# Decoding 4-bit weights in four VectorE steps, with ScalarE spreading the bytes and VectorE making the first half's low parts

## The edit

The spread of a byte over the two halves of a word (a copy scaled by 2^9 + 2^21, from the low byte of each word) goes to ScalarE, for each group ahead of its decoding. VectorE's decode has four steps instead of seven: the sign bits by one AND with shift, the magnitude bits by one AND with OR, and the two products with the scale as before. The codes and the scales of a group have a semaphore each. The low parts of the gelu-up products of the first 14 units go from GpSimd to VectorE, between the decode steps of a unit. `wo_hi` shares the memory of `ga_t`, and `dec_a` has two buffers.

```diff
-DECODE_STEPS = 7
+DECODE_STEPS = 4
-POOL_UNITS = 2 * (GROUPS - 1)
-STEPS_AT_START = 8
+STEPS_AT_START = 5
+SPREAD = float((1 << 9) + (1 << 21))
+MAGNITUDE, SIGN = 0x0E000E00, 0x10001000
...
+            def spread(g):
+
+                act.wait_ge(bits_in[g], 16)
+                if g >= 2:
+                    act.wait_ge(spread_used, g - 1)
+                low_bytes = wbuf[:, g, 0, :].bitcast(U8)[:, ::4]
+                act.activation(dec_a[:, g % 2, :], low_bytes, ACT.Copy, scale=SPREAD).then_inc(spread_done, 1)
...
             norm1_out(0)
+            spread(0)
             v_high(0)
             qk_high(0)
+            spread(1)
             norm1_out(1)
             max_rows(0)
             exps(0, 0, HT)
+            spread(2)
             out_high(0)
...
+            spread(3)
             max_rows(1)
...
+                if n % 2 == 0 and 4 <= n // 2 + 3 < GROUPS:
+                    spread(n // 2 + 3)
...
-            for n in range(POOL_UNITS):
-                G = n // 2 + 1
-                if n % 2 == 0 and G > 1:
-                    low_gu(G, G % 2, G)
-                inter_low(pool, n, n % 2, n >= 2)
-                if n % 2 and G > 1:
-                    low_d(G, G % 2, G)
-                if n == 3:
+            for G in range(2, GROUPS):
+                low_gu(G, G % 2, G)
+                low_d(G, G % 2, G)
+                if G == 2:
                     rsqrt(N_LN2 + 1)
...
                     if s == 0:
-                        dve.tensor_scalar(dec_a[:], bits, 0xFF, None, ALU.bitwise_and).then_inc(chain, 1)
+                        dve.tensor_scalar(dec_b[:], dec_a[:, g % 2, :], SIGN, 3, ALU.bitwise_and,
+                                          ALU.logical_shift_left).then_inc(sign_done, 1)
                     elif s == 1:
-                        dve.tensor_scalar(dec_b[:], dec_a[:], 4097.0, None, ALU.mult).then_inc(chain, 1)
+                        dve.wait_ge(sign_done, g + 1)
+                        dve.scalar_tensor_tensor(dec_b[:], dec_a[:, g % 2, :], MAGNITUDE, dec_b[:],
+                                                 ALU.bitwise_and, ALU.bitwise_or).then_inc(spread_used, 1)
                     elif s == 2:
-                        dve.tensor_scalar(dec_a[:], dec_b[:], 0x70007, 9, ALU.bitwise_and,
-                                          ALU.logical_shift_left).then_inc(chain, 1)
-                    elif s == 3:
-                        dve.tensor_scalar(dec_b[:], dec_b[:], 0x80008, 12, ALU.bitwise_and,
-                                          ALU.logical_shift_left).then_inc(chain, 1)
-                    elif s == 4:
-                        dve.tensor_tensor(dec_a[:], dec_a[:], dec_b[:], ALU.bitwise_or).then_inc(chain, 1)
...
-                return STEPS_AT_START + 2 * n if n <= 3 else STEPS_AT_START + 6 + 7 * (n - 3) // 2
+                return STEPS_AT_START + n if n <= 3 else STEPS_AT_START + 3 + 2 * (n - 3)
...
-                elif n >= POOL_UNITS:
-                    if n == POOL_UNITS:
-                        dve.wait_ge(i_lo, n)
-                    inter_low(dve, n, n % 2)
...
-                decode_more(steps_before(n), steps_before(n + 1))
+                half = (steps_before(n) + steps_before(n + 1)) // 2
+                decode_more(steps_before(n), half)
+                inter_low(dve, n, n % 2, n >= 2)
+                decode_more(half, steps_before(n + 1))
```

More of the change, by code:

```diff
@@ L25 @@
 I32 = mybir.dt.int32
+U8 = mybir.dt.uint8
 P = 128
@@ L106, in build_block @@
         wo = sb("wo", [P, D])
-        wo_hi = sb("wo_hi", [P, D], F32R)
+        wo_hi = ga_t[:, 0, :].bitcast(F32R)
         WOS = sb("WOS", [P, OW], F32R)
@@ L138, in build_block @@
         H = sb("H", [P, 2, 2, 2, HALF], F32R)
-        dec_a = sb("dec_a", [P, WORDS], I32)
+        dec_a = sb("dec_a", [P, 2, WORDS], I32)
         dec_b = sb("dec_b", [P, WORDS], I32)
@@ L154, in build_block @@
         wmod_in = [sem("wmod_in0"), sem("wmod_in1")]
-        grp_in = [sem(f"grp_in{g}") for g in range(GROUPS)]
+        bits_in = [sem(f"bits_in{g}") for g in range(GROUPS)]
+        scale_in = [sem(f"scale_in{g}") for g in range(GROUPS)]
+        spread_done = sem("spread_done")
+        spread_used = sem("spread_used")
         out_done = sem("out_done")
@@ L214, in build_block @@
         h_lo = sem("h_lo")
+        sign_done = sem("sign_done")
+        scale_used = sem("scale_used")
         dec_done = sem("dec_done")
@@ L295, in _ @@
             for g in range(GROUPS):
-                sp.dma_start(wbuf[:, g, 0, :].bitcast(I32), packed[g]).then_inc(grp_in[g], 16)
+                sp.dma_start(wbuf[:, g, 0, :].bitcast(I32), packed[g]).then_inc(bits_in[g], 16)
                 sp.dma_start(wbuf[:, g, 1, :],
                              scales[g].unsqueeze(1).to_broadcast([P // REP, REP, WORDS])
-                             ).then_inc(grp_in[g], 16)
+                             ).then_inc(scale_in[g], 16)
             for i in range(0, TILES, 2):
@@ L659, in decode @@
             def decode(g, first=0, last=DECODE_STEPS):
-                bits = wbuf[:, g, 0, :].bitcast(I32)
-                vals = dec_a[:].bitcast(F16).rearrange("p (n e) -> p n e", e=2)
+                vals = dec_b[:].bitcast(F16).rearrange("p (n e) -> p n e", e=2)
                 if first == 0:
-                    dve.wait_ge(grp_in[g], 32)
+                    dve.wait_ge(spread_done, g + 1)
                     if g:
@@ L667, in decode @@
                 for s in range(first, last):
-                    if s:
-                        dve.wait_ge(chain, steps[0])
-                    steps[0] += s < DECODE_STEPS - 1
                     if s == 0:
-                        dve.tensor_scalar(dec_a[:], bits, 0xFF, None, ALU.bitwise_and).then_inc(chain, 1)
+                        dve.tensor_scalar(dec_b[:], dec_a[:, g % 2, :], SIGN, 3, ALU.bitwise_and,
+                                          ALU.logical_shift_left).then_inc(sign_done, 1)
                     elif s == 1:
-                        dve.tensor_scalar(dec_b[:], dec_a[:], 4097.0, None, ALU.mult).then_inc(chain, 1)
+                        dve.wait_ge(sign_done, g + 1)
+                        dve.scalar_tensor_tensor(dec_b[:], dec_a[:, g % 2, :], MAGNITUDE, dec_b[:],
+                                                 ALU.bitwise_and, ALU.bitwise_or).then_inc(spread_used, 1)
                     elif s == 2:
-                        dve.tensor_scalar(dec_a[:], dec_b[:], 0x70007, 9, ALU.bitwise_and,
-                                          ALU.logical_shift_left).then_inc(chain, 1)
-                    elif s == 3:
-                        dve.tensor_scalar(dec_b[:], dec_b[:], 0x80008, 12, ALU.bitwise_and,
-                                          ALU.logical_shift_left).then_inc(chain, 1)
-                    elif s == 4:
-                        dve.tensor_tensor(dec_a[:], dec_a[:], dec_b[:], ALU.bitwise_or).then_inc(chain, 1)
-                    elif s == 5:
+                        dve.wait_ge(spread_used, g + 1)
+                        dve.wait_ge(scale_in[g], 16)
                         dve.scalar_tensor_tensor(wbuf[:, g, 0, :], vals[:, :, 0], FP16_BIAS, wbuf[:, g, 1, :],
-                                                 ALU.mult, ALU.mult).then_inc(chain, 1)
+                                                 ALU.mult, ALU.mult).then_inc(scale_used, 1)
                     else:
+                        dve.wait_ge(scale_used, g + 1)
                         dve.scalar_tensor_tensor(wbuf[:, g, 1, :], vals[:, :, 1], FP16_BIAS, wbuf[:, g, 1, :],
@@ L762, in _ @@
             normc(0)
-            decode(0, 0, 1)
             gamma_beta(0)
-            decode(0, 1, 4)
+            decode(0, 0, 2)
             rotate(0)
@@ L774, in _ @@
             link(dve.tensor_tensor(wo[:], bank(WO_B, D), ga_b[:], ALU.mult))
-            link(dve.tensor_copy(wo_hi[:], wo[:]))
-            dve.scalar_tensor_tensor(WOS[:, 0:D], wo_hi[:].bitcast(F32), cst[:, C_WM:C_WM + 1], wo[:],
+            link(dve.tensor_copy(wo_hi, wo[:]))
+            dve.scalar_tensor_tensor(WOS[:, 0:D], wo_hi.bitcast(F32), cst[:, C_WM:C_WM + 1], wo[:],
                                      ALU.mult, ALU.add).then_inc(wo_ready, 1)
-            decode(0, 4, 5)
+            decode(0, 2, 3)
             row_max(0, 0, HT)
@@ L784, in _ @@
             compress(1)
-            decode(0, 5, 6)
+            decode(0, 3)
             normc(1)
-            decode(0, 6)
             probs_low(dve, 0, 0, 1)
@@ L791, in _ @@
             decode(1, 0, 2)
+            probs_low(dve, 0, 3, HT)
             decode(1, 2, 3)
-            probs_low(dve, 0, 3, HT)
-            decode(1, 3, 5)
             out_stack(0)
@@ L805, in _ @@
             probs_low(dve, 1, 2, 3)
-            decode(1, 5)
+            decode(1, 3)
             full_h0()
@@ L809, in _ @@
             probs_low(dve, 1, 4, 5)
-            decode_more(0, 4)
+            decode_more(0, 3)
             probs_low(dve, 1, 6, 7)
```

(8 more changed lines are left out.)

## The program it belongs to

```python
NVFP4_LUT = jnp.array([0.0, 0.5, 1.0, 1.5, 2.0, 3.0, 4.0, 6.0,
                       0.0, -0.5, -1.0, -1.5, -2.0, -3.0, -4.0, -6.0])
low, high = W_packed & 15, W_packed >> 4 & 15
vals = NVFP4_LUT[jnp.stack([low, high], -1).reshape(N, -1)] * scales    # per block of 32
...
gate = jnp.einsum('th,nh->tn', xt, Wg)
up = jnp.einsum('th,nh->tn', xt, Wu)
gelu = jnp.tanh(0.7978845608028654 * (gate + 0.044715 * gate ** 3)) * gate * 0.5 + gate * 0.5
inter = gelu * up
out = jnp.einsum('tn,hn->th', inter, Wd)
```

## Where the time went without the edit

| what | value |
|---|---|
| time, median of 3 runs | 239.03 us (237.35 to 239.88) |
| profiled execution, its span | 236.0 us |
| TensorE matmul busy | 200.2 us (85%) |
| VectorE busy | 162.0 us (69%) |
| ScalarE busy | 84.9 us (36%) |
| GpSimd busy | 105.7 us (45%) |
| VectorE busy from 60 to 140 us | 77.7 of 80 us |
| the seven decode steps, 100 to 140 us, four groups | 9.0 + 5.8 + 5.2 + 4.9 + 3.8 + 2.7 + 1.7 = 33.1 us |
| TensorE waiting for the gelu-up product (line 707), 85 to 175 us | 14.6 us in 8 waits |

### One profiled run, no edit

How to read it: one execution, slowest core, us unless ns; L and a number is a source line. 1 busy time by engine, 2 the same in 40 slices (tenths; PEclk the granted TensorE clock), 3 DMA queues, 4 the chain that set the end, 5 groups by cost and what they waited for, 6 DMA issues and landing times. The chain is left out here.

```text
span 236.0 us, 3087 instructions
## 1 busy us (share of the span) xinstructions
PE 200.2 (85%) x1064; PEld 159.2 (67%) x1064; DVE 162.0 (69%) x265; ACT 84.9 (36%) x143; POOL 105.7 (45%) x78
## 2 busy tenths in 40 slices
PE   7797896997679575977786969997989999999992
PEld 2483584754458355766675858886769888888991
DVE  1676978779799999999999991259583333333334
ACT  2100405151757231415160507743614535525230
POOL 4430418060517563665775928646235256236200
PEclk9979975699999999999999799999999999999997
DMA  6999765200000000000000000000020000000002
GB/s 193 342 288 212 201 202 178 99 3 0 0 0 1 0 3 0 1 0 0 1 3 0 0 0 3 0 0 0 0 92 0 3 0 0 0 0 0 3 0 89
DMA packets 5645, 11.31 MB, mean 48 GB/s; under 512 B 544, under 2 KB 2752, under 8 KB 5632
## 3 DMA queue, kind: packets, MB, share of 16 engines
q1 hardware_dynamic: 5216, 10.82, 15.5%
q10 hardware_dynamic: 416, 0.33, 0.6%
HBM read 10.09 MB, written 1.05 MB: 47 GB/s over the span
## 5 line engine op out<-in xcount | busy, mean ns | idle before, releaser
L853 PE MATMUL ps<-H,WS 128*128 128x512 f32 x384 | 97.2, 397 | 18.9 <-DVE wmod_sb L707 16.7
L853 PEld LDWEIGHTS ps<-H,WS 128*128 128x128 f32 x384 | 69.6, 189 | 36.9 <-DVE wmod_sb L707 21.0
L853 PEld LDWEIGHTS ps<-WS,IS 128*128 128x128 f32 x384 | 50.9, 194 | 4.2 <-issue 2.1
L853 PE MATMUL ps<-WS,IS 128*128 128x256 f32 x384 | 52.2, 287 | 1.5 <-DVE wmod_sb L707 1.3
L404 ACT ACTIVATE IS<-wmod_sb 128x512 fp32r<-128x512 f32 x32 | 20.2, 632 | 85.3 <-DVE wmod_sb L707 52.0
L495 POOL TENSOR_TENSOR WS<-wbuf,WS 128x1024 fp32r<-128x1024 f32 x16 | 40.4, 2526 | 8.9 <-ACT WS L385 8.9
L500 POOL TENSOR_TENSOR WS<-wbuf,WS 128x512 fp32r<-128x512 f32 x16 | 22.9, 1433 | 39.8 <-ACT WS L392 39.8
L707 DVE TENSOR_TENSOR wmod_sb<-ps,wmod_sb 128x512 f32<-128x512 f32 x32 | 22.0, 687 | 26.6 <-PE ps L853 22.2
L277 POOL TENSOR_TENSOR IS<-wmod_sb,IS 128x512 fp32r<-128x512 f32 x14 | 20.7, 1479 | 27.8 <-ACT IS L404 25.6
L277 DVE TENSOR_TENSOR IS<-wmod_sb,IS 128x512 fp32r<-128x512 f32 x18 | 12.8, 710 | 24.9 <-ACT IS L404 24.2
L398 ACT ACTIVATE wmod_sb<-ps 128x512 f32<-128x512 f32 x32 | 18.8, 586 | 6.4 <-PE ps L853 6.4
(11 more groups left out here) (117 smaller groups left out, 215.3 us busy)
## 6 DMA issues: line engine op xcount, KB each, us to landing
wbuf<-packed SPq DMA_DIRECT2D x8, 384.0 KB
wbuf<-scales SPq DMA_DIRECT2D x8, 384.0 KB
xres<-x SPq DMA_DIRECT2D x2, 512.0 KB, 6.2
wmod_sb<-wmod SPq DMA_DIRECT2D x1, 1024.0 KB, 10.5
out<-xres SPq DMA_DIRECT2D x4, 256.0 KB, 2.2
wmod_sb<-wmod SPq DMA_DIRECT2D x1, 512.0 KB, 6.6
rope_sb<-rope SPq DMA_DIRECT2D x1, 512.0 KB, 11.1
cst<-consts SPq DMA_DIRECT2D x1, 322.0 KB, 4.9
```

The costliest lines, as they stand in the source:

```text
L853: return pe.matmul(o, lhsT, rhs, start=start, stop=stop)
```

## Timing with the edit

Run time went down by 8.8%.

The changed kernel takes 217.97 us (216.85 to 218.53), against 239.45 us (237.35 to 239.89) for the kernel before on the same chip: a ratio of 0.912, with a 95% interval of 0.907 to 0.917. The profiled execution spans 215.7 us, 20.3 us less than before. Medians and ranges in this document are of all runs of a kernel, ratios of the runs within 1.5% of its fastest alone.

What follows compares the result with a forecast made beforehand. VectorE was taken to bound the kernel between 60 and 140 us. Gains of 12.6 us from six groups and about 2 us in the attention, less about 2.5 us for new waits, gave 12 us: 227 us, range 220 to 234.

Steps and rivals of the forecast that it cites:

- VectorE sets the pace of the first half: Gate, up and down products, 60 to 140 us: VectorE busy 9.84 of 10 us, TensorE 7.78.
- TensorE's wait of 14.6 us for VectorE: TensorE waiting for the gelu-up product from 85 us on; claimed as about the ceiling of the gain.
- the larger term is the neighbour: First-half decode: GpSimd loses 14 operations, 3.0 us per group, so VectorE is held up less, with a third of the swing left.
- the steps' gain at 2.2 us a group: VectorE's decode: one AND, one multiply and one AND with shift removed, 0.55, 0.56 and 1.04 us by medians.
- the whole cost of the moved low parts, 1.4 us: Two low parts at 0.71 us added to VectorE for each weight group.
- The size per group: First-half decode with low parts on VectorE: 6.2 us against 8.3, a gain of 2.1 us for each group.
- The seven steps, priced at 8.3 us: VectorE's old decode, its cost per group taken from the table.
- The four new steps: VectorE's new decode per group: 3.4 us at the undisturbed minimum, 4.8 us with about a third of the swing left.
- The count: Six groups in the first half, each gaining 2.1 us, 12.6 us in all.
- The 2.5 us set aside for new waits: Taken off the gain: TensorE becomes the limit, and ScalarE takes eight more passes ahead of the attention's copies.
- The 2 us for the groups decoded in the attention: Decode during the attention, ahead of the first half's products: a further gain of about 2 us.

## Looking back

### Why the prediction missed: right way and place, wrong carrier and too small

The prediction was 227 us with a range of 220 to 234 us; the kernel came to 217.97 us.

The main cause of the gain is the shorter decode on VectorE, the engine that set the first half's pace. The four-step decode alone, its spread on ScalarE and the low parts left on GpSimd, took 217.29 us, a ratio of 0.913 (0.905 to 0.921); the whole change has 0.912. Moving the low parts alone, with the seven steps kept, took 235.35 us, a ratio of 0.985 (0.981 to 0.989). A unit is 128 hidden features of one half of the tokens, and VectorE forms one gelu-up product for each; the weights of two units, a group, are decoded together. Between the products of units 1 and 11 the kernel took 56.8 us before, 44.9 us with the decode alone and 43.0 us with the whole change.

In what follows, a hold-up is the time of an operation above its shortest duration in the run.

- That VectorE sets the pace of the first half was right. Its products follow each other with next to no gap but its own work, and TensorE's idle time before the gate and up matmuls fell from 18.9 to 3.7 us.
- That TensorE's wait of 14.6 us for VectorE is about the ceiling held for that stage: between the products of units 0 and 11 the gain was 14.2 us. VectorE is still a little slower there than TensorE: a pair of units takes 8.6 us, and at the second half's rate of 118 matmuls in 20 us its 48 matmuls would take an estimated 8.1 us.
- The step that failed: "the larger term is the neighbour", that is, taking GpSimd's low parts away frees VectorE more than the removed steps do. The prediction had the steps' gain at 2.2 us a group, set the whole cost of the moved low parts, 1.4 us, against it, and looked for the rest in fewer hold-ups by GpSimd. Measured between units 1 and 11, the removed steps alone gained 12.0 of the 13.8 us, and the move added 1.9 us. VectorE's decode there took 42.4 us before, 29.3 us with the four steps alone (2.8 us less a group), and 22.5 us with the move as well; its hold-ups were 18.8, 13.8 and 7.1 us. So the shorter decode brings fewer hold-ups with it, which the prediction left out, and of what the move saves in the decode, 6.7 us of hold-ups, nothing is left behind the 7.2 us of low parts that VectorE takes over. The 1.9 us lie in VectorE's other operations, 1.6 us shorter in all, and in a wait of 1.25 us for a low part on GpSimd that falls away. The decode alone was 1.3 us ahead at unit 1, so both kernels took the same time.
- The hold-ups themselves are real. The changed kernel with 14 GpSimd subtractions added that no other engine waits for took 230.75 us, 13 us more than without them.
- The size per group was too small: 2.1 us forecast, 2.8 us as the mean of the five pairs from unit 1 to unit 11. The seven steps, priced at 8.3 us, took 9.3 us a group there. Part of that is a misreading: the 33.1 us in the table of the kernel before leave out the first two steps of the first of its four groups, and with them it is 35.1 us, 8.8 us a group, by which the same sum would have given 15 us instead of 12. The four new steps took 5.0 us a group, 4.8 forecast; that is luck, as no row shows the part of the hold-ups that it kept, 1.4 us, and in the pair of units 7 to 9 they were 2.7 us.
- The count was too large, which hid part of that: of the six groups, one is decoded ahead of unit 0, and only five lie between the units.
- The 2.5 us set aside for new waits were not needed. TensorE's longest waits on ScalarE between 40 and 160 us are 0.4 and 0.3 us in all, so the spread, 0.84 us eight times, found room on an engine that was busy 36% of the time.
- The 2 us for the groups decoded in the attention were too little: the first product came 4.5 us earlier. It came at 75.78 us with the decode alone and at 80.94 us with the move alone, against 80.77 us before, so this too goes with the decode. TensorE's mean granted clock from 20 to 60 us was 0.83 before and after. The size is not firm: with the 14 subtractions added, which come later in the program, the same product started at 72.63 us. That the decode steps stand in VectorE's order ahead of copies that the attention waits for is an argument that no run tested.

The sum of the misses on the profiled runs: 14.2 us where 12.6 were forecast, 4.5 where 2 were, 1.6 behind unit 11 where none was, and 2.5 taken off for nothing. Together that is 8.2 us, the difference between 20.3 and 12.1 us. What the 1.6 us are stays open.

### What to carry to other kernels

Where one engine runs without gaps, write down its work for one repeat, each operation's own time (the minimum of its durations) apart from its hold-ups, and add up what a change does to each; here that sum gives the measured pair within 0.3 us. Do it over the whole stage and not for one repeat alone: in one pair the decode alone and the whole change were 0.04 us apart, over five pairs 1.9 us. An operation moved from a neighbour that causes hold-ups to the engine that suffers them gains the hold-ups less its own time, which came to nothing in this kernel's time; the steps that were dropped gained their own time and 5.0 us of hold-ups besides. Ask a change's two halves apart: a small edit beside a large one can look like the cause.

### What the runs showed of the hardware

- A VectorE operation that was held up by GpSimd had most of its own time still to run when GpSimd's operation ended. One of 0.95 us on two SBUF inputs took 2.56 us and ended 0.81 us behind the end of the GpSimd operation that had been running when it began. From 60 us on, all 19 held decode steps with two inputs, in the kernels before and after, ended 0.81 to 0.83 us behind GpSimd's end, and all 12 held steps with one input (0.55 us when free) 0.41 or 0.42 us behind it. The product of PSUM and SBUF (the gelu-up product) took 676 to 693 ns in all 32 cases before, whatever GpSimd did. The Trainium skill, "SBUF — State Buffer", section "Who interferes with whom", says that a VectorE instruction with two SBUF inputs contends with a GpSimd instruction that reads SBUF, and that the second to issue blocks until the first has finished. The trace agrees, with these numbers.
- It goes both ways: GpSimd's low part of 128 x 512 took 1.30 us in some places of the kernel with the four-step decode alone and 2.02 us in others. Two of the long ones began while VectorE's held step of 3.04 us was still running, and ended 1.16 and 1.17 us behind its end.
- The kernel with the four-step decode alone, in which GpSimd was busy 9.77 of 10 us, was as fast as the one with the whole change, in which it was busy 5.84 of 10 us and VectorE made the low parts. A busy GpSimd by itself says little of what it costs.
- ScalarE read every fourth byte and wrote 768 int32 words in 829 to 846 ns in all eight cases.
- Sixteen matmuls of 128 x 32 near the start took 1.97 us in the changed kernel and 3.44 us with the spread on VectorE; TensorE's mean granted clock from 13 to 17 us, as a share of full speed, was 0.82 in the first and 0.56 in the second.
